# Value weights of the first batch by another route, and sums of squares once per four heads, in a transformer layer on eight cores

## What was changed

Three things change. The value weights' first half for the first batch is loaded as f32 by SyncE's queue in four pieces, behind the third x tile, into a region that is free then, and GpSimd turns it into bf16 in eight copies; `v_group` waits for each copy instead of for the whole load, and GpSimd loads the gate's weights before it copies. SyncE no longer waits for the fourth x tile. `v_group` runs one tile behind the transposes instead of two (in the first batch). And `stats` runs once per quad, over all four windows in four groups of 32 columns of TensorE's array, where it ran once per half quad in two such groups; `stat_max` then takes one maximum over 128 partitions per quad.

```diff
-LAG_V = 2
+LAG_V = 1
...
+    wvf = R1[:, 4096:8192]
...
             if tt == 0:
-                t.wait_ge(s_wv[half], 16 * (s + 1))
+                if g > 0:
+                    t.wait_ge(s_wv[half], 16 * (s + half))
...
             for fc in range(NFC):
+                if g == 0:
+                    t.wait_ge(s_wc, fc + 1)
                 mm = t.matmul(bank[:, 0:512], xnT[:, fc * L + tt * 128: fc * L + (tt + 1) * 128],
...
-        def stats(h):
-            t.wait_ge(s_sq, h + 1)
-            if h > 0:
-                t.wait_ge(s_sr, h)
-            o = (h % 2) * 2048
+        def stats(q):
+
+            t.wait_ge(s_sq, 2 * q + 2)
+            if q > 0:
+                t.wait_ge(s_sr, q)
             for eo in range(2):
-                for w2 in range(2):
-                    mm = t.matmul(P[6][32 * w2:32 * w2 + 32, 0:512], e32[:, :],
-                                  sqb[:, o + eo * 1024 + w2 * 512: o + eo * 1024 + w2 * 512 + 512],
-                                  start=(eo == 0), stop=(eo == 1))
+                for win in range(NWIN):
+                    o = win // 2 * 2048 + eo * 1024 + win % 2 * 512
+                    mm = t.matmul(P[6][32 * win:32 * win + 32, 0:512], e32[:, :],
+                                  sqb[:, o:o + 512], start=(eo == 0), stop=(eo == 1))
             mm.then_inc(s_sp, 1)
...
-                        if win % 2 == 1:
-                            h = half_no(s, tq, qd, win // 2)
-                            if h > s * 16:
-                                stats(h - 1)
+                        if win == 1 and (tq, qd) != (0, 0):
+                            stats((s * 2 + tq) * NQ + qd - 1)
...
-            v.reduce_max(stat[:, col:col + 1], P[6][0:64, 0:512], axis=AX.X).then_inc(s_sr, 1)
+            v.reduce_max(stat[:, q % 8:q % 8 + 1], P[6][:, 0:512], axis=AX.X).then_inc(s_sr, 1)
...
-        g.wait_ge(s_x[1], 16)
-        load_v(0)
         g.dma_start(out=gws[:, :], in_=gw_d).then_inc(s_gw, 16)
+        for fc in range(NFC):
+            if fc % 2 == 0:
+                g.wait_ge(s_wf[fc // 2], 16)
+            g.tensor_copy(Z[:, fc * 512:(fc + 1) * 512], wvf[:, fc * 512:(fc + 1) * 512]).then_inc(s_wc, 1)
...
         for tt in range(NT):
             x_load(0, tt)
-            if tt == NFIRST - 1:
-
-                y.wait_ge(s_x[tt], 16)
+            if tt == 2:
+
+                for i in range(4):
+                    y.dma_start(out=wvf[:, i * 1024:(i + 1) * 1024],
+                                in_=wv_d[0, :, i * 1024:(i + 1) * 1024]).then_inc(s_wf[i], 16)
```

More of the change, by code:

```diff
@@ L159, in build_program @@
     nmr = sb("nmr", (128, NT), F32)
-    stat = sb("stat", (64, 16), F32)
-    sthi = sb("sthi", (32, 16), F32)
+    stat = sb("stat", (128, 8), F32)
+    st4 = sb("st4", (32, 32), F32)
     stm = sb("stm", (32, 8), F32)
@@ L203, in build_program @@
     s_ms = sem("ms")
+    s_wf = [sem("wf%d" % i) for i in range(4)]
+    s_wc = sem("wc")
     s_wv = [sem("wv0"), sem("wv1")]
@@ L234, in build_program @@
     s_m2 = sem("m2")
-    s_m3 = sem("m3")
     s_m4 = sem("m4")
@@ L487, in tensor_program @@
                 if tt == 4:
-                    stats(s * 16 + 15)
+                    stats(s * 8 + 7)
                 if tt == 11:
@@ L592, in v_out, with stat_max @@
             v.tensor_copy(vh[:, o:o + 512], P[4 + tt % 2][:, 0:512]).then_inc(s_ve, 1)
[L594 to L599, removed]
-            v.reduce_max(stat[:, col:col + 1], P[6][0:64, 0:512], axis=AX.X).then_inc(s_sr, 1)
+        def stat_max(q):
+            v.wait_ge(s_sp, q + 1)
+            if q >= 8:
+                v.wait_ge(s_m1, q // 8)
+            v.reduce_max(stat[:, q % 8:q % 8 + 1], P[6][:, 0:512], axis=AX.X).then_inc(s_sr, 1)
         def evict(s, icol, e, tt):
@@ L729, in vector_program @@
                                                op0=ALU.add, op1=ALU.mult).then_inc(s_t4, 1)
[L730 to L736, removed]
+                        if win == 2 and (tq, qd) != (0, 0):
+                            stat_max((s * 2 + tq) * NQ + qd - 1)
+            stat_max(s * 8 + 7)
+            v.wait_ge(s_sr, (s + 1) * 8)
+            for win in range(NWIN):
+                mm = v.tensor_copy(st4[:, win * 8:(win + 1) * 8], stat[win * 32:(win + 1) * 32, :])
+            mm.then_inc(s_m1, 1)
             v.wait_ge(s_m1, s + 1)
-            v.tensor_tensor(sthi[:, :], sthi[:, :], stat[0:32, :], op=ALU.max).then_inc(s_m2, 1)
+            v.reduce_max(stm[:, :], st4[:, :].rearrange("p (w c) -> p c w", c=8),
+                         axis=AX.X).then_inc(s_m2, 1)
             v.wait_ge(s_m2, s + 1)
-            v.reduce_max(stm[:, :], sthi[:, :].rearrange("p (c h) -> p c h", h=2),
-                         axis=AX.X).then_inc(s_m3, 1)
-            v.wait_ge(s_m3, s + 1)
             v.tensor_tensor(stp[:, :], stm[:, 0:4], stm[:, 4:8], op=ALU.mult).then_inc(s_m4, 1)
@@ L867, in square @@
             if h >= 2:
-                sc.wait_ge(s_sp, h - 1)
+                sc.wait_ge(s_sp, h // 2)
             if h == 16:
@@ L1079, in sync_program @@
                 acc_load(s, 0, tt)
-            y.wait_ge(s_sp, 16 * (s + 1))
+            y.wait_ge(s_sp, 8 * (s + 1))
             if s == 0:
```

## The computation

```python
xn = _layernorm(x)                       # x: (16, 2048, 1024) f32
x = x + attn(xn) + ffn(xn)
# attn: 16 heads of 64
q = xn @ Wq.T + bq; k = xn @ Wk.T + bk; v = xn @ Wv.T + bv
q = apply_rope(q) * scale;  k = apply_rope(k)
attn = softmax(where(i < j, -1e5, q @ k.T));  o = (attn @ v) @ Wo.T + bo
# ffn: 8 experts of 1024x1024, all computed, weighted by the gate
g = softmax(xn @ gate_w + gate_b);  w = g * (g >= 0.1);  w = w / sum(w)
out = sum_e w[:, e] * (xn @ expert_w[e] + expert_b[e])
```

## Baseline

| what | value |
|---|---|
| time, median of 3 runs | 1814.36 us (1812.86 to 1973.94) |
| profiled execution, its time | 1823.24 us |
| its span | 1821.7 us (cores 1802.2 to 1821.7) |
| TensorE busy | 1751.6 us, 96% |
| VectorE, ScalarE, GpSimd busy | 45%, 50%, 10% |
| granted TensorE clock by stretch | 1.00 in every stretch of the first 250 us |
| TensorE busy, 10 to 20, 20 to 30, 30 to 40 us | 3.04, 5.72, 7.23 us |
| moved by DMA, 0 to 10, 10 to 20, 20 to 30 us | 189, 153, 317 GB/s |

### One profiled run, no edit

How to read it: one execution, slowest core, us unless ns; L and a number is a source line. 1 busy time by engine, 2 the same in 40 slices (tenths; PEclk the granted TensorE clock), 3 DMA queues, 4 the chain that set the end, 5 groups by cost and what they waited for, 6 DMA issues and landing times.

```text
span 1821.7 us, 39438 instructions; the slowest of 8 cores (1802.2 to 1821.7 us)
## 1 busy us (share of the span) xinstructions
PE 1751.6 (96%) x14492; PEld 806.6 (44%) x14578; DVE 827.6 (45%) x1477; ACT 908.1 (50%) x1554; POOL 189.8 (10%) x186
## 2 busy tenths in 40 slices
PE   4999999999999999999999999999999998999999
PEld 2444444444444444445444344444444444444444
DVE  5677434444344334643216773334333343344443
ACT  4422487777877781004311335787777876700000
POOL 0366200000000000000005660000000000000000
PEclk9999999999999999999999999999999999999999
DMA  9545502121226425253624544122111264152133
GB/s 255 94 91 116 162 6 47 34 48 37 49 48 164 94 49 133 42 93 79 176 109 96 109 94 127 26 37 37 25 37 37 49 132 92 34 141 47 25 97 134
DMA packets 105015, 150.44 MB, mean 83 GB/s; under 512 B 58880, under 2 KB 59136, under 8 KB 98176
## 3 DMA queue, kind: packets, MB, share of 16 engines
q1 hardware_dynamic: 97056, 97.18, 19.3%
q0 software_dynamic: 7776, 50.74, 16.6%
HBM read 156.07 MB, written 25.30 MB: 100 GB/s over the span
## 4 chain that ended last, share of the span: by engine, by line
PE 87%; issue 4%; DVE 3%; DMA 2%; SPq 1%; POOL 1%; ACT 1%; another core or an unknown queue 0%; DVEq 0%; POOLq 0%; ACTq 0%
PE P L383 31%; PE P L363 23%; PE P L476 9%; PE P L412 6%; PE P L432 6%; PE P L315 6%; PE P L440 3%; DVE s_R L617 2%; DMA s_kT<-s_R 1%; SPq L1071 1%; DMA s_gws<-gw 1%; PE P L358 1%; PE P L338 1%; PE P L300 1%; DVE s_st L556 0%
## 5 line engine op out<-in xcount | busy, mean ns | idle before, releaser
L918 ACT ACTIVATE s_Z<-P,s_negm 128x512 bf16<-128x512 f32 (+3 forms) x1280 | 698.6, 625 | 207.4 <-PE P L412 202.7
L617 DVE SCALAR_TENSOR_TENSOR s_R<-P,s_wcol,s_R 128x512 f32<-128x512 f32 x512 | 369.4, 748 | 562.0 <-PE P L383 380.7
L383 PE MATMUL P<-s_w,s_xnT 64*128 64x512 bf16 x5120 | 611.3, 378 | 13.0 <-DVE s_R L617 12.3
L383 PEld LDWEIGHTS P<-s_w,s_xnT 64*128 64x128 bf16 x5120 | 264.3, 94 | 273.7 <-issue 61.0
L363 PE MATMUL P<-s_w,s_xnT 128*128 128x512 bf16 x1504 | 332.3, 379 | 4.0 <-DVE s_R L617 2.4
L476 PE MATMUL P<-s_xnT,s_w 128*128 128x512 bf16 x1002 | 225.0, 379 | 6.1 <-DVE s_R L728 3.6
L363 PEld LDWEIGHTS P<-s_w,s_xnT 128*128 128x128 bf16 x1536 | 149.3, 98 | 183.1 <-issue 6.1
L412 PE MATMUL P<-s_qo,s_kT 64*128 64x512 bf16 (+3 forms) x1280 | 201.7, 347 | 6.8 <-ACT s_Z L918 3.0
L432 PE MATMUL P<-s_Z,s_vh 128*32 128x512 bf16 (+3 forms) x2560 | 180.0, 351 | 4.5 <-issue 4.5
L939 POOL DMA_DIRECT2D s_w<-wex x36 | 19.2, 533 | 1329.9 <-PE P L383 981.5
L476 PEld LDWEIGHTS P<-s_xnT,s_w 128*128 128x128 bf16 x1024 | 97.4, 98 | 131.7 <-issue 19.1
(11 more groups left out here) (92 smaller groups left out, 829.9 us busy)
## 6 DMA issues: line engine op xcount, KB each, us to landing
s_w<-wex POOLq DMA_DIRECT2D x36, 1024.0 KB, 9.4
s_R<-x SPq DMA_DIRECT2D x64, 256.0 KB, 5.1
s_kT<-x SPq DMA_DIRECT2D x16, 512.0 KB, 5.7
s_w<-wqk POOLq DMA_DIRECT2D x8, 1024.0 KB, 10.7
s_kT<-s_R SPq DMA_DIRECT2D x128, 64.0 KB, 2.0
s_qo<-s_R SPq DMA_DIRECT2D x128, 64.0 KB, 2.1
s_XS<-rec SPq DMA_DIRECT2D x32, 256.0 KB, 4.2
part<-s_R SPq DMA_DIRECT2D x32, 256.0 KB, 4.2
```

The costliest lines, as they stand in the source:

```text
L383: return t.matmul(P[tt % 2][:, 0:512], xnT[lo:lo + 64, fc * L + tt * 128: fc * L + (tt + 1) * 128], W[ld % 2][lo:lo + 64, fc * 512:(fc + 1 ...
L617: v.scalar_tensor_tensor(a, bank[:, 0:512], wcol[:, tt * 8 + e: tt * 8 + e + 1], a, op0=ALU.mult, op1=ALU.add).then_inc(s_ac, 1)
L918: a = sc.activation(pt(m, kp, h)[:, off:512], P[2 + kp * 2 + h][:, off:512], AF.Exp, bias=negm[:, c:c + 1])
```

## Forecast, written ahead of the run

The prediction took TensorE, 96% busy, to bound nearly the whole kernel. From 1814.4 us it took 6 us for the start and 8.6 us for the sums of squares, giving about 1800 us, with a range of 1793 to 1808.

## Timing with the edit

Run time stayed within half a per cent, up by 0.23%.

The changed kernel took 1816.83 us (median of 12 runs) beside 1812.93 us before: ratio 1.0023, 95% interval 1.0015 to 1.0031. It is slower by about 4 us; 1800 us had been forecast.

A forecast was written before the change was run, and what follows sets the result against it.

The forecast's parts named there:

- 6 us won at the start: First stage, up to the projections: earlier x tiles and value weights were to save about 6 us.
- 8.6 us by the summing: Sums of squares in the projections: 16 calls replace 32 at the same price, saving 16 x 0.54 = 8.6 us.
- all on the path, since the projection matmuls around them wait for nothing: Projections: the whole 8.6 us saved on sums of squares was to shorten the kernel, as TensorE never waits there.
- The price of the summing: Sums of squares on TensorE: eight matmuls in four column groups take the same 0.61 us as four in two.
- these 2.8 MB land at 11 to 16 us: Kernel start: three x tiles and 2 MB of f32 weights, loaded in a row at 189 to 317 GB/s.
- VectorE's stall goes for the most part: Kernel start: VectorE's 6.3 us wait for the fifth x tile was to disappear mostly.
- up to 0.5 us every second tile: First stage, lag of one tile: TensorE waits for the copy out of PSUM, 2 to 3 us over the rest.
- the two ways in which the start could lose: Start's part of the strongest counter-case: late x tiles and slower tile passing; with column groups no closer, about 1820 us.
- the delayed fourth tile: Kernel start, counter-case of about 1820 us: the f32 weights delay the fourth and later x tiles; no separate size given.
- the longer ring: First stage, counter-case: the VectorE, ScalarE, TensorE cycle of about 3.3 us a tile grows by 1 us, 12 us overall.

## Looking back

### Why the prediction was wrong

Predicted was 1800 us, from 6 us won at the start and 8.6 us by the summing. The kernel came out level to slightly slower because neither saving held. With the summing alone changed it was 5 us faster (1.6 to 8.5), a little over half of what was forecast; with the value weights on their new route as well it was back where it had been (ratio 1.0003). The start, where 6 us were to be won, lost 3.

- **The main cause on the side of the summing: the projections had a chain just behind TensorE, and it took its place.** The step "all on the path, since the projection matmuls around them wait for nothing" failed. Four of the eight cores had indeed no wait for VectorE in these stages before; the others, the slowest core among them, waited 3.6 to 6.2 us in both batches together, 3.6 on the slowest. And on the cores without a wait another chain stood close behind, which was not looked at: the rotated halves of keys and queries are moved by SyncE's queue out of a staging area, GpSimd may not write there before they have been moved, VectorE waits for GpSimd, and TensorE for VectorE. On core 0 GpSimd waited 2.85 us for the moves before, and VectorE 0.82 us for GpSimd. With the faster sums these waits became 6.58 and 4.33 us, and TensorE waited 3.29 us. With the weight loads inside the stage cut to an eighth, all of these waits vanished and each projection stage took 115 us on every core, against 118 to 125 us in the changed kernel and 120 to 124 before. So the sums are worth 5 us a stage (120.1 us, a core before without waits, to 115.1), 10 us in all, a little more than the 8.6 forecast. The stage medians show 0.8 and 2.0 us of it. Why GpSimd's wait grew by more than the sums had saved up to there isn't shown.
- **The price of the summing was right.** Eight matmuls in four column groups hold TensorE 0.55 us, four in two groups 0.54 us.
- **Part of what was given back is the clock.** Nothing of it was in the sum. After a gap of 2.67 us the next 16 matmuls took 5.30 us instead of 3.61, with a granted clock of 0.80 to 0.86 there; after 1.42 us it stayed. Eight of the eleven gaps of over 2 us had such a sequel. This falls on some cores and not on others, and the slowest counts.
- **The main cause at the start: the bytes.** The step "these 2.8 MB land at 11 to 16 us" used 256 KB for an x tile. A tile of 128 x 1024 in f32 is 512 KB, so three tiles and 2 MB of weights are 3.7 MB. Of the four pieces of the weights, the third was there at 17.1 us and the last by 18.3, and the fourth tile at 19.6; the first value group ended at 20.1 us and not near 17, and the fifth tile's transposes stood at 30.3 us and not at 24. "VectorE's stall goes for the most part" was wrong: it was 6.3 us on the fifth tile and became 6.6 us on the fourth. From 10 to 20 us the DMA engines were busy for 99% of the time at 333 GB/s. The weights had come through another queue before, but the same bytes had to pass ahead of the same tiles. With three quarters of the weights left out, the stall fell to 0.9 us and the projections began 4.3 us earlier (69.1 us instead of 73.4): that is the gain that fewer bytes would bring, and another queue doesn't. The Trainium skill says the same in "DMA: Bandwidth & Descriptors", section "Issuing engines are not separate DMA queues": transfers issued by different engines run on the same DMA engines and interleave. The trace agrees, here and in the projections, where 64 KB moves by SyncE's queue took up to 9.9 us to land beside GpSimd's loads and at most 3.3 us beside the small ones (core 0).
- **The new route also cost clock at the start, which the sum had at nothing.** From 20 to 40 us the granted clock was 1.00 on all cores before, and with the sums alone changed; in the changed kernel it was 0.83 to 0.91, with the lag put back 0.74 to 0.91. With the lag put back, the fifth tile's transposes came at 29.4 us, 1.5 us earlier than before, but the next two tiles took 8.41 us instead of 6.74 (core 6, against core 4 before). So the lead was gone by the seventh tile.
- **The shorter lag was sized right for its cost.** Forecast were up to 0.5 us every second tile, 2 to 3 us in all, against 1.9 us saved at the end. Two tiles took 7.02 us instead of 6.57, and going back to a lag of two in the changed kernel made the projections begin 1.9 us earlier, net. The saving of one group thus didn't make up for it. The prediction had named the two ways in which the start could lose, the delayed fourth tile and the longer ring, and had the direction of both right; of the ring it feared 12 us, and 0.45 us every second tile came.
- **What stays open.** The sums alone give a ratio of 0.9972, with the new route of the weights 1.0003, with the shorter lag too 1.0023. The steps are -5, +5.6 and +3.6 us, each uncertain by 3 us or more. The last isn't shown at all: its ratio is from another set of runs, in which the kernel before had a median of 1811.8 us and not 1814.1 as in that of the other two, while the two kernels with the new route took 1816.0 and 1816.3 us. The mean over the eight cores, averaged over the runs, is steadier than the slowest core: 1807.3 us before, 1803.3 with the sums alone, 1807.7 with the new route too, 1807.6 with the shorter lag too. By it the sums won 4.0 us, the new route cost 4.4, and the shorter lag nothing that shows. Of the 4.4 us the stage medians put only 0.7 at the start (70.8 to 71.5); where the rest lies wasn't found. Stops of TensorE of 2 us and more in attention, which some cores have in every kernel, explain little of it: over the eight cores of the profiled executions they add up to 21.8 us with the sums alone and 26.7 with the new route too, 0.6 us a core, and to 26.6 us before and 26.5 after. They do bear on the slowest core: that of the kernel before and that of the changed kernel had one of over 4 us. In all executions profiled, 48 of 49 such stops ended 1.1 to 1.7 us after a transfer of the instruction queue had landed; no run isolates them.

### What to carry to other kernels

When the engine that bounds a stage waits for nothing, a cheaper operation on it is worth only the distance to the next chain. Read that distance from the waits of the engines behind it, here GpSimd's for a staging buffer, and on every core, before the saving is put in the sum. For a start that is bound by loads, count the bytes ahead of the tile that is waited for, from shape and type; changing the queue that they come through didn't shorten it here.

### What was unexpected in the hardware

- A 64 KB move by SyncE's queue landed after 2.0 us (median over the kernel), but after 6.5 us (before) and 7.5 us (after, both medians of eight moves on core 0) in a stretch of 18 us in which a weight load of 2 MB in f32 ran beside it. Cutting that load to an eighth took 5 us off a stage that never waited for the load itself.
- GpSimd turned 128 x 512 from f32 into bf16 in 0.61 us (four in 2.42 us), half of the 1.27 us that its two-operand operation of the same shape took.
- A gap of 2 to 5 us in TensorE could cost more than itself: the 16 matmuls after a 2.67 us gap took 1.7 us longer, those after a stop of 4.33 us took 1.55 us longer (3.44 instead of 1.89). A gap of 2.87 us on another core cost nothing more.
- TensorE's stops without a releaser ended 1.1 to 1.7 us after a 16 KB transfer of the instruction queue had landed, in 48 of 49 cases. Such a transfer took 0.9 to 2.5 us there.
